# A decay-masked attention on one core, with and without products of a zero matrix between its matrix products

## The edit

Six calls of `keep_clock`, with 4, 8, 2, 4, 14 and 8 zero products, are taken out: those around the first transposes of the second attention, those around the transposes ahead of the output product, and those around the transposes of the second feed-forward's input. Nothing is put in their place. The other calls, in the first layer, stay.

```diff
             pe.wait_ge(v1_done, H1 * NC)
-            keep_clock(4, bank[3], w1h[:, 0:CH])
             transposes(3, norm_out, (xn_ready[3], lambda c: BPC * (c + 1)), range(0, 1))
-            keep_clock(8, bank[3], w1h[:, 0:CH])
...
             pe.wait_ge(g1_done, NC * KT)
-            keep_clock(2, bank[7], w1h[:, 0:CH])
             transposes(4, norm_out, (xn_second[4], lambda c: BPC * c), range(1, NC), base=4)
-            keep_clock(4, bank[0], w1h[:, 0:CH])
             for c in range(NC):
                 pe.wait_ge(xt_lo[4], KT * (c + 1))
                 rows_product(wo1_full, 0, lambda k: (wo1(w1h, k), wo1(w1l, k)),
                              range(c * BPC // 2, (c + 1) * BPC // 2))
-            keep_clock(14, bank[7], w1h[:, 0:CH])
...
             transposes5(0)
-            keep_clock(8, bank[7], w1h[:, 0:CH])
             ffn(fs[1], 5, (JT1 // 2, 8), 3, unpacked, (wo1_done, B // 2), lambda: transposes5(1))
```

## The program it belongs to

```python
def _L1_xattn_ref(x, k, v, Wh, wg_w, wo_w, gn_gamma, gn_beta):
    ...
    scores = jnp.einsum('bshe,bthe->bhst', Q, K) / jnp.sqrt(jnp.float32(hd))
    Dn = _decay_masks(h, s)
    masked = scores * Dn[None, :, :, :]
    A = jnp.maximum(jnp.abs(masked.sum(axis=0)), 1.0)
    O = jnp.einsum('hst,bthe->bshe', A, V).reshape(b, s, dim)
    ...
    Y = (O - mu) / jnp.sqrt(var + GN_EPS) * gn_gamma + gn_beta
    W = jax.nn.relu(x @ wg_w)
    return W * Y @ wo_w
...
x = x + _L1_xattn_ref(_layernorm(x, axis=-1), ctx_2048, ctx_2048, ...)
x = x + _L1_ffn_ref(_layernorm(x, axis=-1), ...)
```

## Baseline

| | |
|---|---|
| time, median of 3 (lowest to highest) | 359.34 us (357.93 to 359.80) |
| time of the profiled execution | 356.83 us |
| span of the profiled execution | 355.0 us |
| mean granted TensorE clock | 0.986 |
| busy PE / VectorE (DVE) / ScalarE (ACT) / GpSimd (POOL) | 90% / 74% / 44% / 26% |
| second attention, from its first zero products to the second feed-forward's first product | 172.72 to 211.25 us |
| zero products of the lines that the change touches | 40 of 128 x 512 |

### Profiler output for the unedited kernel

The page is one execution under the profiler, slowest core; times in us unless marked ns, Lnnn a source line. Parts: engine busy times, 40 slices in busy tenths (PEclk is TensorE's granted clock), DMA queues, the critical chain, the costliest instruction groups (busy, mean ns, idle before and its releaser), DMA issues.

```text
span 355.0 us, 5950 instructions
## 1 busy us (share of the span) xinstructions
PE 319.2 (90%) x2234; PEld 265.8 (75%) x2234; DVE 263.0 (74%) x475; ACT 157.7 (44%) x236; POOL 92.7 (26%) x74
## 2 busy tenths in 40 slices
PE   7959887867597999999897998999999999999995
PEld 5748765545474788888785977888888888888884
DVE  1596999793959778789877978795867777776754
ACT  4653578999515454543744552231313131313130
POOL 1074452212003244444404020303122130404040
PEclk9969999999999999999999899999999999999999
DMA  7900022020005100000020000311112020200003
GB/s 227 379 3 1 0 91 90 2 89 4 0 2 141 39 1 0 0 0 3 0 87 4 0 3 0 89 29 62 51 40 69 20 86 3 88 1 0 0 0 120
DMA packets 7100, 16.15 MB, mean 45 GB/s; under 512 B 1064, under 2 KB 3240, under 8 KB 7080
## 3 DMA queue, kind: packets, MB, share of 16 engines
q1 hardware_dynamic: 5304, 14.69, 13.0%
q10 hardware_dynamic: 1776, 1.18, 1.2%
HBM read 14.82 MB, written 1.05 MB: 45 GB/s over the span
## 4 chain that ended last, share of the span: by engine, by line
PE 50%; issue 31%; DVE 9%; ACT 5%; POOL 4%; POOLq 0%; DVEq 0%; ACTq 0%
PE ps L1247 8%; PE ps L1243 8%; PE ps L1244 8%; PE ps L1259 4%; PE ps L1260 4%; PE ps L1262 4%; DVE mx L761 2%; PE ps L1001 2%; ACT xn L454 2%; PE ps L1013 2%; POOL rs L325 2%; PE ps L993 1%; PE ps L995 1%; PE ps L994 1%; PE ps L1358 1%
## 5 line engine op out<-in xcount | busy, mean ns | idle before, releaser
L874 DVE TENSOR_TENSOR mid<-ps,gact 128x512 f32<-128x512 f32 x48 | 33.1, 690 | 40.4 <-PE ps L1247 33.4
L650 ACT ACTIVATE gact<-ps 128x512 f32<-128x512 f32 x32 | 19.1, 597 | 90.8 <-PE ps L1247 90.8
L401 POOL TENSOR_TENSOR sll<-wf,slh 128x1536 fp32r<-128x1536 f32 x8 | 28.6, 3571 | 106.2 <-ACT slh L412 106.2
L1243 PE MATMUL ps<-xth,slh 128*128 128x512 f32 x128 | 50.7, 396 | 0.0
L1247 PE MATMUL ps<-xth,sll 128*128 128x512 f32 x128 | 50.7, 396 | 0.0
L1244 PE MATMUL ps<-xtl,slh 128*128 128x512 f32 x128 | 50.4, 394 | 0.0
L1259 PE MATMUL ps<-slh,hidh 128*128 128x256 f32 x128 | 36.2, 282 | 1.4 <-DVE hidl L880 1.3
L1262 PE MATMUL ps<-sll,hidh 128*128 128x256 f32 x128 | 36.2, 283 | 0.0
L1260 PE MATMUL ps<-slh,hidl 128*128 128x256 f32 x128 | 36.2, 282 | 0.0
L880 DVE TENSOR_TENSOR hidl<-mid,hidh 128x512 fp32r<-128x512 f32 x48 | 33.2, 693 | 1.7
L878 DVE CAST hidh<-mid 128x512 fp32r<-128x512 f32 x48 | 31.9, 664 | 1.6
(11 more groups left out here) (189 smaller groups left out, 749.5 us busy)
## 6 DMA issues: line engine op xcount, KB each, us to landing
packed<-in_packed SPq DMA_DIRECT2D x9, 384.0 KB
scl<-in_scl SPq DMA_DIRECT2D x9, 384.0 KB
traw<-in_tern SPq DMA_DIRECT2D x4, 768.0 KB, 4.3
w<-in_w SPq DMA_DIRECT2D x2, 768.0 KB, 9.7
ct<-in_ctx SPq DMA_DIRECT2D x2, 512.0 KB, 6.9
x<-in_x ACTq DMA_DIRECT2D x2, 512.0 KB, 12.8
out<-x SPq DMA_DIRECT2D x4, 256.0 KB, 2.3
w<-in_w SPq DMA_DIRECT2D x1, 512.0 KB, 4.0
```

The source lines that it names most:

```text
L401: pool.tensor_tensor(sll[:, slot, :, :], wf[:, :, :], slh[:, slot, :, :].bitcast(F32), ALU.subtract).then_inc(f["slot_ready"], 1)
L874: dve.tensor_tensor(mid[:, u % 2, :], bank[2 * (u % 2) + 1], gact[:, u % 2, :], ALU.mult).then_inc(f["pair_free"], 1)
L1243: pe.matmul(out, wts[0], xth[:, e, cols(c)], start=(e == 0), stop=False)
```

## A guess before measuring

The prediction took waits on other engines and copies, not TensorE, as the limit, with the clock afterwards deciding: 359.3 - 0.6 + 0.6 + 2.7 = 362.0 us, 8 times in 10 between 358.8 and 364.8.

## On the chip

The kernel now needs 0.96% more time.

The kernel without the forty zero products took 362.09 us (361.91 to 363.19), beside 358.87 us (357.93 to 359.80) for the kernel before: a ratio of 1.0096, 95% interval 1.0060 to 1.0132, so it is slower, by 3.2 us at the medians, a little under 1%. The profiled execution took 361.95 us, with a span of 360.2 us and a mean granted clock of 0.965 (0.986 before).

The account below looks back on a forecast made before the run.

Parts of the forecast that it names:

- TensorE is not the limit there, the clock is what decides: Where the change acts, TensorE waits for norms and copies; zero products cost little, the clock of the real products afterwards decides.
- First transposes: Second attention: without eight zero products score products start about 1.2 us earlier, the clock may halve; saving counted 0.6 us.
- Output product: Second attention: the clock falls there already and may stay low into the real products without six zero products; +0.6 us.
- one slow set of transposes: Measure for the output product's term: eight transposes at the lower clock, 0.68 us, taken as about 0.6 us.
- Input of the feed-forward: Second feed-forward: idle of about 3.67 us lets the clock fall, slowing one chain; 2.8 us at most, +2.7 taken.
- The first transposes were counted with +0.68 us: Feed-forward's input: the first part of the chain behind the idle wait, transposes at the fallen clock, +0.68 us.
- The six gate products: Feed-forward's input, after the transposes: each 0.24 us at full clock, by estimate twice that, +1.46 us.
- The second transposes: Feed-forward's input, after the six gate products: last part of the slowed chain, +0.68 us.
- The loop of the feed-forward stays as it is: Second feed-forward: the dense feed-forward restores the clock, so its loop does not change.
- The other side: All three places: the clock stays at 1.00 through the waits, only the score products' 1.2 us come back, 358.1 us.

## Afterwards

### Why the prediction came out right, and which of its steps did not

The kernel became slower, 362.09 us where 362.0 was forecast. The main cause is the fall of TensorE's clock ahead of the second feed-forward: without the fourteen and eight zero products around the transposes of its input, TensorE sits idle for 3.48 us, the granted clock goes from 1.00 to 0.50, and 2.02 us are lost on the chain of waits that sets the end. Those twenty-two removed alone made the kernel 2.8 us slower at the medians (ratio 1.0080, 1.0053 to 1.0107), with 2.1 us on the same part of the chain. The sizes below are parts of that chain, in one trace of each kernel.

- *TensorE is not the limit there, the clock is what decides.* It held but for the score products. Removing 40 products, by estimate 9.6 us of TensorE's time at 0.24 us each, did not shorten the kernel; it became longer by what the clock did to the products behind each wait. At the score products eight zero products did cost time, which the kernel got back when they alone were removed.
- *First transposes: score products held up by 1.2 us, half of it saved, -0.6 us.* The 1.2 us were real: with only the eight products behind the transposes removed the kernel was 1.4 us faster by the ratio (0.6 to 2.2), and the chain 1.34 us shorter. Counting half of it as saved was the step that failed. With the four products ahead of the transposes gone as well, TensorE idled 2.74 us, the clock fell to 0.50, and sixteen score products took 3.56 us in place of 2.05, which is 1.51 us lost for 1.34 us gained. From the last copy ahead of the second attention to the statistics of its output the chain came out at +0.21 us with all forty gone, and at -0.12 us with those eighteen gone that lie around the first transposes and ahead of the output product.
- *Output product: +0.6 us, as the clock falls there already.* The term was too small: the chain from those statistics to the feed-forward's norm shows +1.06 us, and +1.20 us with only the eighteen gone. The size had been taken from one slow set of transposes. What ran slowly was the output product itself: with all forty gone the transposes ran at 1.00, TensorE idled another 2.35 us, and the clock then fell under the products. The first half of them, which VectorE waits for, took 4.40 us in place of 2.87; 0.51 us came back by an earlier start. The six zero products of this place were not taken out alone; its share is known from the chain only.
- *Input of the feed-forward: +2.7 us.* The mechanism was right and the size was too large: +2.02 us. The first transposes were counted with +0.68 us and gave +0.26 up to the first gate product. They were 0.55 us slower (1.78 us for 1.23), and the eight zero products behind them had held the gate products up a little: with only these eight gone 2.75 us pass from the transposes to the first gate product in place of 2.93, and with all forty gone 3.19. The six gate products were counted with +1.46 and gave +1.34 us; behind the first they took 0.43 us each and not 0.48. The second transposes were counted with +0.68 us for all eight and gave +0.43: only four of them stand ahead of the copy that the chain goes on with, 0.87 us in place of 0.48.
- *The loop of the feed-forward stays as it is.* It held: 135.6 us from the first hidden rows to the end before and after. The granted clock was back at 1.00 by 219 us.
- *The other side: the clock stays at 1.00 through all three waits.* It did not come about; the clock fell at all three places.

That the total came out so near is luck, as the errors cancelled: the terms were -0.6 + 0.6 + 2.7 = 2.7 us and measured +0.21 + 1.06 + 2.02 = 3.29 us, on a kernel before that was itself timed 0.5 us lower in the comparison (358.87 against 359.34 us).

The granted clock was at 1.00 or 0.50 in nearly every one-microsecond window of these traces, and a window between the two is read as holding a change of level. By the Trainium skill, page "TensorE: Matmul & The Clock Gate", section "Part 1: The HAM clock gate", the half rate is the default state and activity releases it. The traces agree as to the fall and the return: in the kernel after the level is 0.50 at 216 us, behind the wait of 3.48 us, and 1.00 again from 219 us on, behind transposes and products that ran without a gap from 214.62 us.

### What to carry to other kernels

Products that fill a wait are judged by two questions: does the clock stay up through the wait because of them, and do they end before the real operands are ready. Here the fourteen ahead of the feed-forward's transposes pass both (they were taken out only together with the eight behind them), the eight ahead of the score products fail the second and cost 1.3 us on the chain, and the eight ahead of the gate products make no measurable difference. Taking all of them out together hides the one call that was worth removing. Where the clock falls, the loss is counted on the products that the next engine waits for, which need not be the first ones behind the wait.

### What the runs showed of the hardware that was not expected

The same wait of 2.51 us, ahead of the transposes of the attention output, did not always end in the same clock. In the kernel before the granted clock was at 0.50 for most of those transposes; in the kernel after, where TensorE runs the same products ahead of this wait, all sixteen ran at 1.00 (1.97 us), and the clock fell only after the next wait of 2.35 us. The same holds where the code up to there does not differ: in two kernels that lacked only zero products of the feed-forward's input, the first eight of those transposes took 1.43 and 1.09 us, behind waits of 2.52 and 2.51 us. Single executions of identical code ahead of the change also differ: in the same four microseconds the kernel after had 0.67 and the kernel before 1.00. Windows of the kernel after, then of the kernel before:

```profile
100.00:104.00 4.00, 3.86 (x20) 3.43 (x20) 1.04 (x4) 0.50 (x2) 0.00 (x0) 0.67 0.00 0
```

```profile
100.00:104.00 4.00, 3.86 (x25) 2.79 (x24) 2.20 (x6) 1.28 (x4) 0.00 (x0) 1.00 0.00 0
```

Twenty and twenty-five products are counted in the same length of time. Such dips are one source of the 2.1 us by which the start of the second attention varies between the six traces: between two calls of zero products of the first layer 5.90 us pass in the kernel after (77.64 to 83.54 us), with the clock at 0.50 from 79 to 82 us, and 4.41 us before (77.89 to 82.30 us), at 1.00. A saving of 0.2 us lies far below this spread. What decides whether one given wait lets the clock fall was not tested.
